# Starting the first layer's gathers after one sorted block and 84 of 196 table products

## What was changed

L0's loop starts when block 0 is listed and 21 of 49 tiles of the table are made. Products 20 to 83 come before it (`TABLED` = 84), with 144 slots (`AHEAD`) among products 56 to 83, about five slots a product. The loop's first 80 items carry two slots each, until slot `PRE + i` is reached. In the loop one product follows every sixth item (`TABLE_PACE`) up to item 666, and a tile's turn every 24th; they share PSUM bank 1, which the sort gives up: the second half of `sort` writes into the free half of bank 0. The gathers of a block wait for as many tiles as `tiles_for` grants; from block 6 on (item 720) for all 49. Whether every block's largest target lies within its tiles is checked at the beginning with the order of the targets; if not, every engine takes the other branch, where the whole table is made first. The table's rows are laid out by node, then type. The ranking of block 1 stays quick; each later one takes about 120 slots, the counts of the next block interleaved. Its running counts always stand in PSUM. The loads of x move from GpSimd's queue to SP's, the bias copies to products 20 to 55, and the iota behind the last item's gather.

```diff
-RANK_FAST, RANK_SLOW = 54, 160
-TABLE_RANKS = 5
+AHEAD = BT + 16
+FIRST, BEHIND, TABLED = 4 * EARLY + 36, 2, 4 * EARLY + 64
+TABLE_PACE = 6
...
+        def lead(i):
+            return min(AHEAD + 2 * i, PRE + i)
+        def slots_at(i):
+            return range(lead(i), lead(i + 1))
+        def product_at(i):
+            n = TABLED + i // TABLE_PACE
+            return n if i % TABLE_PACE == 0 and n < 4 * W else None
+        def turn_at(i):
+            w = TABLED // 4 + i // (4 * TABLE_PACE) + 1
+            return w if i % (4 * TABLE_PACE) == TABLE_PACE // 2 and w < W else None
+        def tiles_for(b):
+            if b == 0:
+                return TABLED // 4 - 2
+            first = b * BT - (W - 1)
+            return min(W, (TABLED + (first - 30) // TABLE_PACE) // 4)
...
-        xt_v = xt_table.rearrange("(r n) o -> n r o", r=REL)
+        xt_v = xt_table.rearrange("(n r) o -> n r o", r=REL)
...
         def product(e, n):
             w, half, q = n // 4, n // 2 % 2, n % 2
-            if n >= XT_BANKS:
+            if n >= TABLED:
+                e.wait_ge(s_xe, n)
+                e.wait_ge(s_xtc, min((n + 3) // 4 + 1, W))
+            elif n >= XT_BANKS:
                 e.wait_ge(s_xe, n - XT_BANKS + 1)
...
-            e.scalar_tensor_tensor(raw_f["row"], raw_i["type"], float(NP_), raw_i["dst"], ALU.mult, ALU.add)\
+            e.scalar_tensor_tensor(raw_f["row"], raw_i["dst"], float(REL), raw_i["type"], ALU.mult, ALU.add)\
...
+            c.add(e.tensor_tensor(over, raw_i["dst"].rearrange("p (g e) -> p g e", e=P)[:, 0:PART_BLOCKS, P - 1],
+                                  limits, ALU.is_ge))
...
         def table_io(e):
-            for n in range(2 * EARLY, 2 * W):
-                store_xt(e, n)
+            for w in range(EARLY, W):
+                if w + 2 < W:
+                    load_x(e, w + 2)
+                store_xt(e, 2 * w)
+                store_xt(e, 2 * w + 1)
+        def part_gather(e):
+            e.wait_ge(s_flag, 1)
+            flag = e.value_load(unsorted[0:1, 0:1], min_val=0, max_val=1)
+            with e.If(flag == 1):
+                order_move(e)
+                e.sem_inc(s_sorted, 1)
+                for i in range(PART_ITEMS):
+                    gather(e, i, W)
+            with e.Else():
+                e.sem_inc(s_sorted, 1)
+                for i in range(PART_ITEMS):
+                    b = block_of(i)
+                    if i == 0 or b != block_of(i - 1):
+                        e.wait_ge(s_xst[0], 16 * tiles_for(b))
+                        e.wait_ge(s_xst[1], 16 * tiles_for(b))
+                    gather(e, i, tiles_for(b))
...
         def l0_gather(e):
...
+            for i in range(PART_ITEMS, ITEMS):
+                gather(e, i, W)
+            e.iota(w_row.rearrange("p (i k) -> p i k", k=2), [[1, PAIRS], [0, 2]], base=0, channel_multiplier=0,
+                   allow_small_or_imprecise_dtypes=True).then_inc(s_items, 1)
...
         def l0_scalar(e):
...
+            for i in range(ITEMS):
+                for t in slots_at(i):
+                    slot(t)
+                if turn_at(i) is not None:
+                    keep_x(e, turn_at(i))
+                if product_at(i) is not None:
+                    keep_product(e, product_at(i))
...
         def l0_tensor(e):
...
-                ins = e.matmul(pb[0:COLS - P, 1, 0:2 * P], hot_c[:, t % SORT_HOTS, P:COLS], vals, start=(u == 0),
+                ins = e.matmul(pb[0:COLS - P, 0, 2 * P:4 * P], hot_c[:, t % SORT_HOTS, P:COLS], vals, start=False,
                                stop=last, skip_group_check=True)
...
             for i in range(ITEMS):
-                slot(PRE + i)
+                for t in slots_at(i):
+                    slot(t)
                 if i == WALK_AT + 24:
                     walk_spread_ends(e)
                 total(i)
+                if turn_at(i) is not None:
+                    turn_x(e, turn_at(i))
+                if product_at(i) is not None:
+                    product(e, product_at(i))
...
             def rank_part(t):
...
+                        if s == 0:
+                            offsets(b)
+                        for j in range(max((s - 2) * (W + 1) // RANK_ROWS, 0), min((s - 1) * (W + 1) // RANK_ROWS, W + 1)):
                             scatter(b, j)
+                            if j >= 2 and b + 1 < BLOCKS:
+                                count(b + 1, j - 2)
+                        if s == 119:
+                            finish(b)
```

More of the change, by code:

```diff
@@ L373, in phase, with block_of @@
                 todo.append(parts.get(n))
+        def block_of(i):
+            return min((i + W - 1) // BT, BLOCKS - 1)
+        def lead(i):
[13 more added lines that the diff above has]
+            return min(W, (TABLED + (first - 30) // TABLE_PACE) // 4)
+        PART_BLOCKS = next(b for b in range(BLOCKS) if tiles_for(b) == W)
+        PART_ITEMS = PART_BLOCKS * BT - (W - 1)
+        assert block_of(PART_ITEMS) == PART_BLOCKS and block_of(PART_ITEMS - 1) == PART_BLOCKS - 1
         s_padded, s_consts, s_rawload = sem("s_padded"), sem("s_consts"), sem("s_rawload")
@@ L385, in build @@
         falls = edge_s[:, 0:RAW_G * P]
-        fall_sum = edge_s[:, RAW_G * P:RAW_G * P + 1]
+        over = edge_s[:, RAW_G * P:RAW_G * P + PART_BLOCKS]
+        fall_sum = edge_s[:, RAW_G * P + PART_BLOCKS:RAW_G * P + PART_BLOCKS + 1]
+        limits = stats[:, 0:PART_BLOCKS].bitcast(I32)
         s_flag, s_sorted = sem("s_flag"), sem("s_sorted")
@@ L399, in x_slot, with x_landed @@
             return 2 if w == W - 1 else w % 2
+        def x_landed(w):
+            if w < EARLY + 2:
+                return s_x[w % 2], 16 * (w // 2 + 1)
+            used, before = ((s_w0, 16 * KC), (s_nextload, 64))[w % 2]
+            return used, before + 16 * ((w - EARLY - 2) // 2 + 1)
         def load_x(e, w):
@@ L527, in edges_float @@
             e.memset(raw_next[:, last], JUNK).then_inc(s_padded, 1)
+            c = Chain(e, s_dv0)
+            for b in range(PART_BLOCKS):
+                c.add(e.memset(limits[:, b:b + 1], P * tiles_for(b)))
             e.wait_ge(s_rawload, 16 * 12)
@@ L740, in table_io, with gather @@
         def table_io(e):
-            for n in range(2 * EARLY, 2 * W):
-                store_xt(e, n)
+            for w in range(EARLY, W):
[3 more added lines that the diff above has]
+                store_xt(e, 2 * w + 1)
+        def gather(e, i, tiles):
+            q, k = divmod(i, 4)
+            if i < T:
+                got.done(e, block_of(i))
+            else:
+                e.wait_ge(s_close, LISTED)
+            if k == 0 and q >= SUM_ROWS:
+                summed.done(e, (q - SUM_ROWS) * 4 + 3)
+            e.indirect_dma_start(sum_rows[:, q % SUM_ROWS, k, :], None, xt_table[0:tiles * P * REL, :],
+                                 bass.IndirectOffsetOnAxis(ap=idx_all[:, i:i + 1], axis=0))\
+                .then_inc(s_rows[q % SUM_ROWS], 16)
@@ L1146, in l0_vector @@
             e.memset(x_in[:, 2, :], 0.0).then_inc(s_xz, 1)
+            c.add(e.memset(ones_p, 1.0))
             c.add(e.memset(cum_w[:, 0, :], 0.0))
@@ L1162, in l0_vector @@
             c(e.memset(part_b[:, 1, :], 0.0))
-            for t in range(PRE):
+            for t in range(AHEAD):
                 slot(t)
             step = mid_vector(e)
-            e.wait_ge(s_xtc, W)
-            c(e.memset(ones_p, 1.0))
             for i in range(ITEMS):
```

225 lines of the change are left out of this document (126 added, 99 removed).

## The computation

```python
# 6250 nodes of 256 features, 200000 edges (src, dst sorted), 8 edge types
xt = einsum('ni,rio->rno', x, weight)            # a table row for each type and node
messages = xt[edge_type, dst]
h = relu(segment_sum(messages, src, 6250) + bias)
x = layernorm(x + h)                             # L0
x = layernorm(x + transformer_layer(x, edge_weight1, src, dst))   # L1: attention along the edges, FFN
...
```

## Where the time went without the edit

| | us |
|---|---|
| three runs | 6370.28, 6381.30, 6396.28 |
| median | 6381.3 |
| span of the profiled execution | 6384.2 |

### Its profile

One profiled execution on the slowest core, in us unless ns is written; L12 is line 12 of the kernel. 1 busy time (PEld: TensorE's weight loads), 2 busy tenths in 40 slices (PEclk: granted clock), 3 DMA queues, 4 the chain that ended last, 5 costly groups with the idle time before them and its releaser, 6 DMA issues. The chain is left out here.

```text
span 6384.2 us, 87308 instructions
## 1 busy us (share of the span) xinstructions
PE 4813.9 (75%) x20011; PEld 3228.2 (51%) x20011; DVE 4590.7 (72%) x14055; ACT 2915.4 (46%) x7582; POOL 3197.8 (50%) x3370
## 2 busy tenths in 40 slices
PE   8986666666666666557777777877777777788898
PEld 4543334333333333334566665666666666666666
DVE  6977777777777777556377777777777777777766
ACT  4764444444444444002355555555555555555322
POOL 2025565555656566665255555555555555554000
PEclk9997787787777878678889988899899989889999
DMA  6432222222222222335455555555555555555100
GB/s 192 138 120 82 83 85 82 83 83 81 84 83 83 83 84 84 107 91 175 140 156 166 161 161 162 157 168 162 162 161 163 165 162 168 157 162 154 52 11 28
DMA packets 346029, 779.02 MB, mean 122 GB/s; under 512 B 75122, under 2 KB 176519, under 8 KB 345525
## 3 DMA queue, kind: packets, MB, share of 16 engines
q0 software_dynamic: 214608, 659.52, 35.5%
q1 hardware_dynamic: 127285, 111.00, 5.6%
q10 hardware_dynamic: 3632, 2.88, 0.2%
HBM read 691.52 MB, written 81.59 MB: 121 GB/s over the span
## 5 line engine op out<-in xcount | busy, mean ns | idle before, releaser
L1719 POOL DMA_INDIRECT big<-kv_table,walk_s x1664 | 1578.5, 949 | 1246.9 <-PE pb L1758 601.7
L757 POOL DMA_INDIRECT big<-xt_table,big x1617 | 1542.3, 954 | 1044.6 <-issue 504.0
L932 PE MATMUL pb<-big,walk_s 128*128 128x256 f32 x3234 | 1285.1, 494 | 457.9 <-DVE node_a L1143 200.4
L766 ACT ACTIVATE walk_s<-walk_s,big 128x128 f16<-128x128 f16 x3136 | 1076.9, 393 | 1197.4 <-DVE walk_s L1065 656.7
L1143 DVE TENSOR_TENSOR node_a<-node_a,pb 128x256 f32 (+1 forms) x1617 | 667.0, 413 | 680.2 <-remote 369.2
L1758 PE MATMUL pb<-big,early 128*128 128x264 f32 x3328 | 1000.5, 450 | 188.2 <-issue 169.9
L932 PEld LDWEIGHTS pb<-big,walk_s 128*128 128x128 f32 x3234 | 650.8, 246 | 628.5 <-issue 526.3
L1894 DVE TENSOR_TENSOR big<-big,pb 128x1024 f32<-128x1024 f32 x416 | 505.7, 1216 | 573.0 <-PE pb L1742 287.8
L1742 PE MATMUL pb<-node_a,late 128*128 x3328 | 869.7, 407 | 20.5 <-ACT late L1821 13.6
L1758 PEld LDWEIGHTS pb<-big,early 128*128 128x128 f32 x3328 | 698.3, 221 | 362.3 <-issue 223.9
L843 PE MATMUL pb<-walk_s 128*128 128x256 f16 x1568 | 501.2, 322 | 420.9 <-ACT walk_s L766 272.4
(11 more groups left out here) (313 smaller groups left out, 5743.8 us busy)
## 6 DMA issues: line engine op xcount, KB each, us to landing
xt_table<-big SPq DMA_DIRECT2D x98, 512.0 KB
big<-kv_table,walk_s POOLq DMA_INDIRECT x1664
big<-xt_table,big POOLq DMA_INDIRECT x1617
late<-pen_table SPq DMA_DIRECT2D x832, 12.1 KB
kv_table<-big SPq DMA_DIRECT2D x49, 256.0 KB
x_store<-big SPq DMA_DIRECT2D x49, 128.0 KB
big<-in_x POOLq DMA_DIRECT2D x48, 128.0 KB, 3.3
big<-x_store SPq DMA_DIRECT2D x6, 1024.0 KB, 11.9
```

The source lines that it names most:

```text
L757: e.indirect_dma_start(sum_rows[:, q % SUM_ROWS, k, :], None, xt_table, bass.IndirectOffsetOnAxis(ap=idx_all[:, i:i + 1], axis=0))\
L766: ins = e.activation(hot_v[:, t % SORT_HOTS, v, :], hot_q[:, t % SORT_HOTS, :], ACT.Copy, scale=part_c[:, t:t + 1])
L932: e.matmul(pb[:, bank, 0:D], one_hot, sum_rows[:, q % SUM_ROWS, k, :], start=True, stop=True)\
L1719: e.indirect_dma_start(rows[:, q % ROW_RING, k, 0:2 * D], None, kv_table, bass.IndirectOffsetOnAxis(ap=src_i[:, i:i + 1], axis=0))\
```

## A guess before measuring

Gathers were taken to be paced by their consumers, capped near 1.55 us an item. Start -156, second slots +55, products +49, ranking 0 and rest +3 sum to -49 us off the 6381.3 median: 6332 us, range 6255 to 6430.

## Measured

The edit saved 0.58% of the run time.

The changed kernel took 6353.7 us (median of 10 runs), the kernel before 6383.3 us beside it on the same chip. The ratio is 0.9942, with a 95% interval of 0.9922 to 0.9961: **37 us faster** by the ratio, where 49 were forecast (the two medians by themselves lie 30 us apart, which is inside that interval). The profiled execution is one of the quicker ones: its own time is 6327.4 us and its span 6325.7 us.

A forecast was written before the change was run, and what follows sets the result against it.

The forecast's parts named there:

- Earlier start: Ahead of the loop: first gather at 275 us, 156 us earlier, bounds 265 and 319 us.
- Two slots: First 80 items of the loop, each also sorting a second slot: 184 us against 129, +55 us, bounds 0 and +86.
- 98 products: Products in items 80 to 671 of the loop: 0.5 us each, +49 us, bounds 0 and 294 us.
- Rival C: The product's copy in ScalarE's queue delays the weighing: 98 products cost 147 us, time 6430 us; chance 0.14.
- the prediction's own sign: Items 80 to 671 above 1.75 us, with ScalarE idle ahead of the product copies, would show Rival C.
- The cap: Gather loop: a pace capped near 1.55 us an item, under which added work hides.
- Ranking moved: Three blocks' rankings, some 156 us of VectorE, leave the stretch before the loop: 0 us, bounds 0 and +104.
- Rival A: Loop products cost nothing, half of the second slots too; extra matmuls raise the clock: 6255 us; chance 0.21.
- B: Ranking and slots in the loop are paid in full, idle time being a tax on load: 6403 us; chance 0.15.
- D: 56 table stores beside the gathers cost at most 90 us: 6422 us; chance 0.03.
- E: The flag rises, so the whole table is made before the loop: time far above; chance 0.01.

The follow-up runs named there:

- the second profile: The changed kernel itself, unaltered, profiled again on another chip: span 6364.6 us, ratio 0.9947 to the kernel before.
- the products cut: Changed kernel with 97 of the 98 loop products cut to one matmul of 64 columns: adds 80 to 672 took 979 us, against 1031.
- the late copy: Changed kernel with ScalarE copying each loop product two items later in its queue: ratio 0.9887 to the kernel before.

## Looking back

### Why the prediction was right, and where its terms were not

The forecast of 6332 us is 12 below 6381.3 x 0.9942 = 6344, the side was right, and the time lies in the range. But two terms were some 20 us too dear and one 50 to 60 us too cheap, and nothing in the working makes these errors cancel: that the sum came out so close is in good part luck.

*Earlier start: -176, not -156.* The bound was ScalarE, as counted, but 20 us came off my working. Slot 58 came at 190 us, not 200: I had kept's pace for the slots of the quick ranking, and with fewer products beside them VectorE ran full, 64.75 of 66 us. The 84 slots from there took 62 us, not 70: ScalarE's 68 us were the times of its groups of instructions added up, and these overlap: it was busy for 62.69 of 64. Listing and issue took 2 us, not 5.

*Two slots: +32, not +55.* I added 0.57, 0.41 and 0.1 us to a busy time of 1.21 us an item. The three are sums of mean durations; 1.21 is time in which the engine had anything on it. Neighbouring instructions on VectorE overlap: in the second profile's 263 to 434 us the durations of its 766 instructions add up to 220 us, in 171 us of which 156 are busy. Divided by 220/156 the added 1.08 become 0.77, the item 1.98 and the 80 items 158 us of work; 156.6 were measured from add 0 to add 80, against 98.0 before. So 59 us of work came in, not 86, and 27 of them went into time that had been idle, of which 14 us stayed. My stage of 184 us was 13 too long; the other 10 us come from the base, 129 us by the gathers where the adds make it 139. One slot an item, tried alone, confirms the size: 33 us.

*98 products: +100 to +109, not +49.* The mechanism was in the step, the size was not. I priced a product at 0.5 us for the queue order, against a flat pace under which more work would hide. The runs show two prices of about 0.5 us each: the copy that holds up the weighing (50 us), and TensorE's own time (52 us), of whose 2.0 us a product about a quarter is not covered. The rest is some 0.14 us. Rival C decided "from 1.0 us a product", and a product cost 1.0 to 1.1; the whole came out faster only because the start and the slots were better than forecast. By the prediction's own sign (above 1.75 us an item, with ScalarE idle ahead of the copies) this stage is rival C's: 1044 us for 592 items is 1.76, and ScalarE's waits for products were 3.8 us and not "mostly under 1 us".

*The cap.* "A cap near 1.55 us an item, under which work hides" is the reading that failed. The pace comes with the gathers, that much of it held: without three quarters of them the same load runs at 1.19 us. But the idle time is no pool that takes any work: ranking hides in it, as the earlier trace rows had shown, and half a microsecond of each product's time on TensorE does not. The 98 copies, turns and stores do, nearly whole.

*Ranking moved: nothing, as forecast.* Items 672 to 1616 are 8 to 15 us quicker, although VectorE has 1060 busy us there instead of 1016 (the same two stretches of both kernels). But profiles whose code is the same in that stage took anything from 1445 to 1472 us, so no more than "nothing" can be read from it.

*Rival A.* The clock did rise, 0.79 to 0.91 at the same busy share of TensorE (714.62 of 1044 us, 637.10 of 944), and fell back to 0.79 with the products cut. With it the matmuls of the sums went from 489 to 433 ns. Rival A's time did not follow: with this gain in them, the products still cost 100 to 109 us. The Trainium skill, "TensorE: Matmul & The Clock Gate", Part 1, says that activity releases the throttle; the rise with the products and the fall without them agree with it. The busy share does not tell the clock, though: with the late copy TensorE was busy for more of the stage, 740.09 of 981 us, at 0.85. *B* fell: no tax on ranking. *D*: at most 14 us, not 90. *E*: the gathers left early, so the branch is the intended one.

### What to carry to other kernels

When a step of one engine is queued ahead of work that another engine asks for next, price the wait of the asking engine, not the idle time in front of the step; two slots of slack on the asking side were worth about as much as moving the step. Add busy time, not mean durations, when neighbouring instructions overlap. Before calling idle time free, take away what may cause it: one run with a quarter of the gathers told that the idle time came with them, which no list of waits had named.

### What the hardware showed that was not expected

Gathers that nobody is shown to wait for cost every engine time: the earlier trace rows and the waits name TensorE's sums, other engines or "remote", no DMA, yet with a quarter of the gathers the loop goes from 1.59 to 1.19 us an item, and GpSimd then waits for the sums in 556 of 704 us. What the trace shows beside them is late semaphores: VectorE's were raised up to 5.2 us and TensorE's up to 8.7 us behind the end of the instruction, those of ScalarE's weighings never, and with a quarter of the gathers none of these.

VectorE's one-hots are also longer beside a gather, which their means (290 ns with all gathers, 296 with a quarter) hide. In the kernel before, the 143 of L1065 that touch no gather's issue on GpSimd take 272 ns and none over 283; the 449 that do take 296, the longest 535. With a quarter of the gathers it is 282 against 356 ns. The adds are not longer (411 ns beside an issue, 419 without). The Trainium skill, "SBUF — State Buffer", Who interferes with whom, says that VectorE in some modes and GpSimd block each other; the durations of the one-hots agree with it. But the three one-hots of an item lose only some 38 of the 944 us in this way (an estimate: the extra time of those that touch an issue), and no run here tells whether such a block stands behind the late semaphores too.

The granted clock differed where TensorE's busy time hardly did: 637 of 944 us at 0.79 before, 715 of 1044 at 0.91 with a product's four matmul records in a row in every sixth item. With a quarter of the gathers, and no product, it was 0.97.

The attention behind the last add, the same in all, took 3343 to 3410 us in the profiles of the changed kernel and its variants with the whole table, on at least three chips.
